# GpSimd adds pairs of softmax key blocks; TensorE takes the denominators from the sums

**Profiler page.** How to read it: one execution, slowest core, us unless ns; L and a number is a source line. 1 busy time by engine, 2 the same in 40 slices (tenths; PEclk the granted TensorE clock), 3 DMA queues, 4 the chain that set the end, 5 groups by cost and what they waited for, 6 DMA issues and landing times.

```text
span 1997.6 us, 39636 instructions
## 1 busy us (share of the span) xinstructions
PE 1789.1 (90%) x12407; PEld 835.7 (42%) x12408; DVE 1304.2 (65%) x3797; ACT 1063.2 (53%) x1898; POOL 731.8 (37%) x755
## 2 busy tenths in 40 slices
PE   5999999999999999999999999999953798999934
PEld 2223333343434333343434433343333677777723
DVE  5566677777777776777777776777555454554435
ACT  1455465555556465555556465554631566666612
POOL 1111214141423324142423324141445577777720
PEclk7999999999999999999999999999975899999955
DMA  2202203030312213030312203030114455433369
GB/s 72 64 11 54 51 24 95 8 95 11 88 26 73 66 34 99 12 88 12 87 30 70 68 31 98 1 88 1 46 35 129 137 158 163 150 109 110 102 192 321
DMA packets 130826, 155.29 MB, mean 78 GB/s; under 512 B 19678, under 2 KB 93170, under 8 KB 130688
## 3 DMA queue, kind: packets, MB, share of 16 engines
q1 hardware_dynamic: 113408, 117.76, 21.5%
q0 software_dynamic: 16896, 35.69, 5.3%
q10 hardware_dynamic: 384, 0.00, 0.0%
HBM read 65.03 MB, written 55.84 MB: 61 GB/s over the span
## 4 chain that ended last, share of the span: by engine, by line
PE 76%; DVE 10%; issue 4%; DMA 3%; SPq 3%; ACT 2%; POOL 2%; POOLq 0%; DVEq 0%; ACTq 0%
PE psum L1602 12%; PE psum L1556 12%; PE psum L1538 12%; PE psum L1575 11%; PE psum L1651 6%; PE psum L1664 5%; DVE rowmax L1182 5%; PE psum L1404 3%; PE psum L1559 2%; DMA y_scratch<-avn,d_tile 2%; PE psum L1478 2%; PE psum L1457 2%; PE psum L1444 2%; PE psum L1432 1%; PE psum L1433 1%
## 5 line engine op out<-in xcount | busy, mean ns | idle before, releaser
L1182 DVE TENSOR_REDUCE rowmax<-psum 128x1 f32<-128x512 f32 x1024 | 675.6, 682 | 240.5 <-PE psum L1602 239.7
L1602 PE MATMUL psum<-arena 128*128 128x512 bf16 x1024 | 364.6, 393 | 39.5 <-DVE rowmax L1182 33.6
L776 ACT ACTIVATE probs<-psum 128x1024 f32<-128x1024 f32 x256 | 248.2, 1021 | 263.3 <-PE psum L1559 251.5
L776 ACT ACTIVATE arena<-psum 128x1024 f32<-128x1024 f32 x256 | 247.7, 1019 | 174.2 <-PE psum L1559 174.2
L1602 PEld LDWEIGHTS psum<-arena 128*128 128x128 bf16 x1024 | 92.7, 98 | 530.1 <-DVE rowmax L1182 365.6
L599 POOL DMA_INDIRECT sorted_scratch<-rows,slot_idx x256 | 250.3, 978 | 166.6 <-DVE slot_idx L1169 91.6
L1556 PE MATMUL psum<-qk 32*128 32x512 f32 x2048 | 296.5, 649 | 1.2 <-ACT probs L776 0.7
L589 POOL CAST part<-qk 128x512 bf16<-128x512 f32 x62 | 39.0, 629 | 429.7 <-ACT qk L711 429.2
L1651 PE MATMUL psum<-qk 128*128 128x256 f32 x544 | 152.3, 404 | 24.1 <-DVE qk L1318 17.7
L1664 PE MATMUL psum<-probs 128*128 x1088 | 156.1, 288 | 0.9 <-ACT probs L844 0.5
L1664 PEld LDWEIGHTS psum<-probs 128*128 128x128 f32 x1088 | 137.5, 195 | 36.7 <-issue 33.9
(11 more groups left out here) (201 smaller groups left out, 2455.3 us busy)
## 6 DMA issues: line engine op xcount, KB each, us to landing
arena<-part SPq DMA_DIRECT2D x256, 128.0 KB, 2.7
qk<-sorted_scratch SPq DMA_DIRECT2D x136, 144.0 KB
probs<-y_scratch SPq DMA_DIRECT2D x64, 256.0 KB, 4.7
x_in<-in_x_dram SPq DMA_DIRECT2D x16, 512.0 KB, 3.6
x_res<-in_x_dram SPq DMA_DIRECT2D x16, 512.0 KB, 4.4
t_scratch<-t SPq DMA_DIRECT2D x16, 512.0 KB
arena<-t_scratch SPq DMA_DIRECT2D x8, 1024.0 KB
out_dram<-probs SPq DMA_DIRECT2D x32, 256.0 KB, 5.1
```

The lines of the kernel that those rows point to most:

```text
L776: a.activation(prob_groups[kb][:, 2 * i:2 * i + 2, :].rearrange("p s n -> p (s n)"), st_pair[i], ACT.Exp, scale=float(C) ** -0.5).then_inc ...
L1182: v.tensor_reduce(rowmax[:, half, kh, h, j:j + 1], ps[:, :], AX.X, ALU.max)\
L1602: t_.matmul(ps[:, :], qs1[:, par, h, qb * P:(qb + 1) * P], ks1[:, par, h, kh * HALF:(kh + 1) * HALF], start=True, stop=True)\
```

**Starting point.**

| item | value |
|---|---|
| time, median of 3 (lowest to highest) | 1998.08 us (1995.94 to 1999.3) |
| profiled execution, its own time | 1999.35 us |
| span of that profile | 1997.6 us |
| TensorE matmul busy | 1789.1 us (90%) |
| VectorE busy | 1304.2 us (65%) |
| ScalarE busy | 1063.2 us (53%) |
| GpSimd busy | 731.8 us (37%) |
| share of TensorE in the chain of waits that ended last | 76% |
| share of VectorE in it | 10% |

**Task.**

```python
qkv = jnp.einsum('oc,bchw->bohw', qkv_w, xn) + qkv_b[:, None, None]
qkv = qkv.reshape(B, n, 3 * hd, H, W)
q, k, v = (qkv[:, :, :hd], qkv[:, :, hd:2 * hd], qkv[:, :, 2 * hd:])
attn = jnp.einsum('bnchw,bncyx->bnhwyx', q, k) / jnp.sqrt(jnp.float32(C))
attn = jax.nn.softmax(attn.reshape(B, n, H, W, H * W), axis=-1)
av = jnp.einsum('bnhwyx,bncyx->bnchw', attn, v).reshape(B, C, H, W)
out = jnp.einsum('oc,bchw->bohw', out_w, av) + out_b[:, None, None]
return x + out
```

**Patch.** For each half, GpSimd adds the exps of key blocks 2i and 2i+1 in place (i = 0 to 3), each pair in two instructions of 1024 columns, once both blocks have been multiplied by the values. TensorE multiplies only the four sums by ones, into one accumulation per half, in two consecutive slots, where before it took eight groups in two accumulations. The shared bank is turned twice per image instead of four times, and VectorE no longer adds two parts. The ring of exps changes its order every half, and ScalarE waits for the sums before it writes over a group. TensorE adds the residual in the projection by a transpose ahead of the projection's matmul instead of a matmul with the identity behind it. The order of work in a slot on TensorE and of the copies between exps on ScalarE changes, and so does the table of slots.

```diff
-    AT = {'den1b': 0, 'q0': 2, 'k0': 3, 'q1': 4, 'k1': 6, 'rank': 5, 't2_0': 7, 'den0a': 8, 't2_1': 10, 'proj0': 11, 'proj1': 12, 'mrow1': 13, 'v0': 14, 'v1': 18, 'den0b': 16, 'z2T0': 15, 'z2T1': 19, 'logits': 20, 'zT0': 22, 'zT1': 23, 'den1a': 25, 'mrow0': 30, 'gram': 28, 'usum': 31, 'xn': 0, 'values1': 1, 'values0': 17, 'x_bias': 31, 'ln1': 10, 'z2': (12, 13, 14, 15), 'gexp': 21, 'ln0': 16, 'z': (18, 18, 20, 20), 'square': 24, 'ln_heads': 24, 'split': (0, 1, 2, 3), 'norm1': 9, 'norm0': 25, 'd16': 22, 'u': 26, 'scatter': (9, 11, 12, 14, 15, 17, 19, 21), 'max1': 12, 'max0': 29, 'kv1': 0, 'kv2': 0, 'kv3': 5, 'slot_numbers': 7, 'stats1a': 8, 'stats1b': 10, 'deviations1': 11, 'gate': (21, 23, 23, 23, 24, 24, 24, 25, 25, 26, 26, 26, 27, 27, 27, 29), 'prefix': (27, 27, 27, 28, 28, 28, 28, 30), 'stats0a': 11, 'stats0b': 16, 'deviations0': 18, 'gsum': 21, 'ss': 25, 'heads': 25, 'turn': 1, 'den_sum': 3, 'sum': (6, 10, 14, 18)}
+    AT = {'q0': 2, 'k0': 3, 'q1': 4, 'k1': 7, 'rank': 1, 't2_0': 8, 't2_1': 10, 'proj0': 11, 'proj1': 12, 'mrow1': 13, 'v0': 14, 'v1': 15, 'z2T0': 17, 'z2T1': 18, 'logits': 19, 'zT0': 23, 'zT1': 27, 'mrow0': 29, 'gram': 28, 'usum': 30, 'xn': 1, 'values1': 0, 'values0': 17, 'x_bias': 27, 'ln1': 10, 'z2': (12, 14, 15, 17), 'gexp': 20, 'ln0': 16, 'z': (19, 19, 20, 20), 'square': 22, 'ln_heads': 26, 'split': (2, 3, 5, 6), 'norm1': 6, 'norm0': 30, 'd16': 20, 'u': 23, 'scatter': (9, 11, 12, 14, 17, 17, 20, 24), 'max1': 12, 'max0': 28, 'kv1': 2, 'kv2': 4, 'kv3': 4, 'slot_numbers': 2, 'stats1a': 8, 'stats1b': 10, 'deviations1': 11, 'gate': (20, 23, 23, 23, 24, 24, 24, 24, 25, 25, 26, 26, 26, 26, 27, 29), 'prefix': (27, 27, 27, 27, 28, 28, 30, 31), 'stats0a': 11, 'stats0b': 12, 'deviations0': 17, 'gsum': 20, 'ss': 25, 'heads': 26, 'turn': 1, 'den_sum': 2, 'sum': (5, 9, 13, 19), 'den1': 5, 'den0': 21}
 
     LAG = {
-        "den1b": -1, "q0": 1, "k0": 1, "q1": 1, "k1": 1, "rank": -3, "t2_0": -2, "den0a": 0, "t2_1": -2,
-        "proj0": -1, "proj1": -1, "mrow1": 0, "v0": 1, "v1": 1, "den0b": 0, "z2T0": -2, "z2T1": -2, "logits": -2,
-        "zT0": -1, "zT1": -1, "den1a": 0, "mrow0": 1, "gram": -1, "usum": -1,
+        "den1": -1, "q0": 1, "k0": 1, "q1": 1, "k1": 1, "rank": -3, "t2_0": -2, "den0": 0, "t2_1": -2,
+        "proj0": -1, "proj1": -1, "mrow1": 0, "v0": 1, "v1": 1, "z2T0": -2, "z2T1": -2, "logits": -2,
+        "zT0": -1, "zT1": -1, "mrow0": 1, "gram": -1, "usum": -1,
     }
     SHARED = {n: (AT[n], LAG[n]) for n in LAG}
-    SUMMED = ()
+    PAIRS, SUM_PARTS = 4, 2
+    SUMMED = (0, 1, 2, 3)
...
-    DENOMINATORS = tuple((SHARED[n][0], SHARED[n][1], int(n[3]), "ab".index(n[4])) for n in ORDER if n[:3] == "den")
+    DENOMINATORS = tuple((SHARED[n][0], SHARED[n][1], int(n[3])) for n in ORDER if n[:3] == "den")
+    DEN_STEPS = ((0, (0, 1)), (1, (2, 3)))
+
+    def ring_slots(n):
+
+        slots = list(range(NKB))
+        for _ in range(n):
+            slots = slots[1::2] + slots[0::2]
+        return slots
...
-            def sum_pair(b, s):
-
-                pool.wait_ge(probs_used, 8 * b + s + 1)
-                even, odd = prob_groups[2 * (s % 4)], prob_groups[2 * (s % 4) + 1]
-                for h in (0, 2):
-                    g.tensor_tensor(even[:, h:h + 2, :], even[:, h:h + 2, :], odd[:, h:h + 2, :], ALU.add)\
-                     .then_inc(summed, 1)
+            def sum_pair(b, half, i):
+
+                n = 2 * b + half
+                pool.wait_ge(probs_used, PAIRS * n + i + 1)
+                slots = ring_slots(n)
+                even, odd = (prob_groups[slots[2 * i + k]].rearrange("p h n -> p (h n)") for k in (0, 1))
+                width = NH * HALF // SUM_PARTS
+                for c in range(SUM_PARTS):
+                    cols = slice(c * width, (c + 1) * width)
+                    last = g.tensor_tensor(even[:, cols], even[:, cols], odd[:, cols], ALU.add)
+                last.then_inc(summed, 1)
...
-                        if j == 0:
-
-                            before_half = 2 * b + half - 1
-                            if before_half >= 0:
-                                act.wait_ge(probs_used, 4 * before_half + kb // 2 + 1)
-                                act.wait_ge(den_turned, 2 * before_half + kb // 4 + 1)
+                        n = 2 * b + half
+                        if n >= 1 and kb in SUMMED:
+                            act.wait_ge(summed, len(SUMMED) * (n - 1) + SUMMED.index(kb) + 1)
+                        elif n >= 1 and kb <= PAIRS:
+                            act.wait_ge(den_ready, n)
+                        group = prob_groups[ring_slots(n)[kb]]
                         for i in range(2):
                             act.wait_ge(st_ready, 32 * b + 4 * s + j + i + 1)
-                            a.activation(prob_groups[kb][:, 2 * i:2 * i + 2, :].rearrange("p s n -> p (s n)"), st_pair[i],
+                            a.activation(group[:, 2 * i:2 * i + 2, :].rearrange("p s n -> p (s n)"), st_pair[i],
                                          ACT.Exp, scale=float(C) ** -0.5).then_inc(exp_done, 1)
+                            if i == 0:
+                                pieces(q, pair, p)
...
                         values_out(image(-1, pair, p)[0], 1)
                     if q == AT["values0"] and in_range(0, pair, p):
                         values_out(image(0, pair, p)[0], 0)
-                    for name in at_quarter(q, pair, p):
-                        if name[:3] != "den":
-                            piece(name, pair, p)
+                    if j % 2 == 1 or not in_range(0, pair, p):
+                        pieces(q, pair, p)
...
-            def turn_denominators(b, half, part_, pair, p):
-
-                n = 2 * (2 * b + half) + part_
-                ps = from_shared(f"den{half}{'ab'[part_]}", pair, p)
-
-                if positive(2 * b + half):
-                    dve.wait_ge(norm_done, 2 * b + half)
-                v.transpose(rden[:, :], ps[:, :]).then_inc(den_turned, 1)
-
-            def denominators(b, half, part_):
+            def turn_denominators(b, half, pair, p):
+
+                n = 2 * b + half
+                dve.wait_ge(den_ready, n + 1)
+                if positive(n):
+                    dve.wait_ge(norm_done, n)
+                v.transpose(rden[:, :], shared_ps[:, :]).then_inc(den_turned, 1)
+
+            def denominators(b, half):
 
                 n = 2 * b + half
                 first = rden[:, :].rearrange("p (b r) -> p b r", r=32)[:, :, 0]
-                dve.wait_ge(den_turned, 2 * n + part_ + 1)
-                if part_ == 0:
-                    v.tensor_copy(rcol[:, 0, :], first).then_inc(rden_step, 1)
-                    return
-                v.tensor_tensor(rcol[:, 1, :], rcol[:, 0, :], first, ALU.add).then_inc(rden_step, 1)
-                dve.wait_ge(rden_step, 3 * n + 2)
-                v.reciprocal(rcol[:, 2, :], rcol[:, 1, :]).then_inc(rden_step, 1)
-                dve.wait_ge(rden_step, 3 * n + 3)
+                dve.wait_ge(den_turned, n + 1)
+                v.reciprocal(rcol[:, :], first).then_inc(rden_step, 1)
+                dve.wait_ge(rden_step, n + 1)
                 v.transpose(rden[:, :].rearrange("p (b r) -> p b r", r=32),
-                            rcol[:, 2, :].unsqueeze(2).broadcast_to([P, HALF // 32, 32])).then_inc(rden_ready, 1)
+                            rcol[:, :].unsqueeze(2).broadcast_to([P, HALF // 32, 32])).then_inc(rden_ready, 1)
...
-                elif name[:3] == "den":
-                    free_shared(name, pair, p)
-                    denominators(name, b, 0)
-                    return
...
-                        t_.matmul(o, avn[:, k * P:(k + 1) * P], woT[:, :], start=True, stop=False)
-                        last = t_.matmul(o, x_res[:, k * P:(k + 1) * P], ident[:, :], start=False, stop=True)
+                        t_.transpose(o, x_res[:, k * P:(k + 1) * P], ident[:, :])
+                        last = t_.matmul(o, avn[:, k * P:(k + 1) * P], woT[:, :], start=False, stop=True,
+                                         skip_group_check=True)
...
-            def denominators(name, b, step):
-
-                half, part_ = int(name[3]), "ab".index(name[4])
-                i = 2 * part_ + step
-                if i in SUMMED:
-                    n = SUMMED.index(i) + len(SUMMED) * (2 * b + half)
-                    pe.wait_ge(summed, 2 * n + 2)
-                groups = (2 * i,) if i in SUMMED else (2 * i, 2 * i + 1)
-                for kb in groups:
-                    for h in range(NH):
-                        last = t_.matmul(shared_ps[HD * h:HD * h + HD, :], ones[:, 0:HD], prob_groups[kb][:, h, :],
-                                         start=(step == 0 and kb == groups[0]), stop=(step == 1 and kb == groups[-1]))
-                if step == 1:
-                    last.then_inc(shared_ready, 1)
+            def denominators(b, half, pairs):
+
+                n = 2 * b + half
+                slots = ring_slots(n)
```

(68 more changed lines are left out.)

**Outcome.** Change in run time: +10.5%.

The changed kernel took 2206.18 us (median of 8 runs, 2205.6 to 2214.22) against 1998.02 us before in the same comparison: 1.1052 times as long, with a 95% interval of 1.1037 to 1.1067. The forecast was 1893 us.

A forecast was written before the change was run, and what follows sets the result against it. TensorE was taken to set the pace, busy 86 of about 88 us per iteration. Savings of 7.7 + 1.3 = 9.0 us per image, 144 over sixteen, less a quarter, gave about 105 us gained: 1893 us, range 1862 to 1955.

The forecast's parts named there:

- The saving on TensorE: TensorE's path per image: 7.7 us from halved denominators and 1.3 from the residual, 9.0 us, 144 us over sixteen images.
- a quarter of the whole: Pipeline: with two PSUM banks for row tiles TensorE meets VectorE more often; a quarter given back, leaving about 105 us gained.
- The residual as a transpose: TensorE's projection: a one-pass transpose takes about 1.2 us per image, the identity matmul 2.5 or more; 1.3 us saved.
- GpSimd's load: GpSimd per image: 16 adds of 2.5 us, 40 us, with the existing 28 makes 68 of 79 us.
- mostly off the path: GpSimd's adds: each pair has about four slots; TensorE waits only if the last pair of a half is late.
- the strongest way to a slower kernel: GpSimd: adds take 4 us under contention, 96 us per iteration, TensorE stalls at denominators, about 2125 us; slower given 0.12.

**Why the prediction was wrong.**

**The main cause.** While GpSimd adds, VectorE's instructions with two SBUF tensors, and its TENSOR_SCALAR instructions on an SBUF tensor, stand still, and VectorE's queue is in order, so row maxima, scores and exps stand behind them. Not every instruction is held: the layer statistics, with one SBUF tensor, took 278 ns in the 88 executions that began inside an add, as they do elsewhere. With the adds cut to 8 columns and everything else as changed, the kernel took 1891.0 us instead of 2206.2, and VectorE's busy time fell by 1569.5 - 1277.8 = 292 us. Four small instructions make up most of that: the low part of the negated row maxima (the second of the two bf16 parts in which they go to TensorE) 139.3 to 8.3 us, two steps of rstd, the reciprocal deviation of the layer norm, 65.0 to 6.5 and 35.1 to 5.6 us, and the product with the head mask 31.5 to 4.7 us, together 246 us. In twelve of the sixteen images the largest of them ran 11.05 us once instead of 0.23, and in the one looked at TensorE idled for 10.24 us. In all, TensorE waited 128.8 us at the matmul that takes the negated maxima (under 1 us with the adds cut) and 135.3 us for row maxima (32.1 with the adds cut, 33.6 in the kernel before).

The Trainium skill, SBUF — State Buffer, section "Who interferes with whom", states that VectorE's second pair of SBUF ports is also GpSimd's: an instruction with two SBUF inputs contends with a GpSimd instruction that reads SBUF, not with one that only writes, and a `tensor_scalar` whose operands allow it can enter a two-port mode that contends with GpSimd too. The runs agree: with two memsets in place of each add, the two-input rstd and head-mask products that began inside a memset took 0.17 and 0.29 us, against 2.29 and 2.36 us inside an add, while the one-input TENSOR_SCALAR of the negated maxima took 3.56 us on average, against 0.20 us with the adds cut to 8 columns. In which mode it ran no trace shows. The row maxima, which read PSUM, took 682 ns with the adds and with them cut.

**The saving on TensorE: right, and the total partly by chance.** The forecast took 7.7 us per image for half of the denominators and gave back a quarter of the whole. The denominators fell from 246 to 127 us, and with TensorE's full count put back, in the new order and with adds of 8 columns, the kernel took 2002.1 us, 111 us more than with half of them. That the kernel with adds of 8 columns lands at 1891.0 us, next to the forecast of 1893, is in part chance: the denominators brought 111 us where 16 x 7.7 = 123 were forecast, the residual's 16 x 1.3 = 21 us cannot be seen, and the quarter that was given back happens to cover both.

**The residual as a transpose: right in kind, a little small.** 1.3 us per image were forecast. The matmuls with the identity were busy for 50.5 us and the transposes for 35.0, (50.5 - 35.0) / 16 = 1.0 us. The kernel with the full count of denominator matmuls and adds of 8 columns stands at 1.0018 times the kernel before, so this and the new order together gained nothing that can be seen.

**GpSimd's load: close.** The forecast gave 2.5 us per add and 68 us of GpSimd per iteration. An add took 2.36 us, and GpSimd was busy for 63 to 66 us of 101. TensorE waited less than 3 us in the whole run for sums, and 26 us for GpSimd in all, less than the 41 us with the adds cut to 8 columns, so GpSimd's lateness did not cost the time.

**The step that failed: "mostly off the path".** The forecast counted the adds as work on an engine with time to spare, and checked only whether GpSimd would be late. What an add does to VectorE was not priced, that is, put at nothing: the full adds cost VectorE 292 us of busy time and the kernel 315 us, against the same kernel with adds of 8 columns. Nor was the strongest way to a slower kernel the right one: it had adds of 4 us under contention and TensorE stalled at the denominators. GpSimd was not slowed; VectorE was, at other instructions.

**What the kernel before had already shown.** At the tail of its pipeline two VectorE products of 128 x 64 meet GpSimd's two 128 x 1024 instructions. In the timeline of VectorE and GpSimd of the kernel before:

```profile
1489.46 1.95 DVE L1104 TENSOR_TENSOR lg<-lg,lred 128x64 f32<-128x64 f32 x1
1496.59 1.98 DVE L1120 TENSOR_TENSOR lg<-lg,lred 128x64 f32<-128x64 f32 x1
...
1489.40 1.93 POOL L651 TENSOR_TENSOR d<-z,gsum 128x1024 f32<-128x1024 f32 x1 [0.94 <-DVE gsum L1236]
1496.56 1.93 POOL L656 TENSOR_TENSOR u<-d,rs 128x1024 f32<-128x1024 f32 x1 [5.23 <-DVE rs L1030]
```

Each took as long as the GpSimd instruction beside it; both usually take 0.22 us. The group's mean told it too, 442 ns against 225 of its neighbours of the same shape. The row maxima were the only VectorE group that the forecast drew on, and they read PSUM.

**A second cost, not priced either: the clock.** After the 10 us in which TensorE idles, its granted clock was 0.59 over the next 7 us of work; from 818 to 830 us it stood at 0.50, the lower of its two levels (1.2 GHz). Over 101 us it was 0.88, where it was 1.00 before; with adds of 8 columns it was 1.00, 1.00 and 0.98 in three windows of 79.5 us. What this cost can be estimated from TensorE's busy time. Without half of the denominators and the saving on the residual, the kernel before would be busy for 1789.1 - (246.2 - 127.1) - (50.5 - 35.0) = 1654.5 us; the changed kernel was busy for 1732.2. So by this estimate about 78 of the 315 us that the full adds cost are matmuls that ran longer, and most of the rest is TensorE waiting.

**One stalled instruction is not the cause.** With the low part of the maxima left out the kernel still took 2202.6 us, since the next VectorE instruction on SBUF, a TENSOR_SCALAR, stood for 10.65 us in its place and TensorE still waited 9.88 us behind it.

**What to carry to other kernels.**

Before work goes to GpSimd, list VectorE's instructions that will run beside it, and look in the trace for one with two SBUF tensors, or a TENSOR_SCALAR on SBUF, that overlaps a GpSimd instruction: its longest time, against its usual one, is the price of one meeting. Idle time of GpSimd is not free time when VectorE's queue is in order and feeds the engine that sets the pace. Removing one stalled instruction moved the stall to the next one here; what counts is the stretch in which GpSimd works without a gap.

**What the runs showed of the hardware that was not expected.**

- A VectorE instruction could be held to the end of a whole run of GpSimd instructions without gaps, not of one instruction: 11.05 us over four adds and a product, 10.65 us over the same run where the low part was left out and another instruction stood in its place, and 9.23 us over eight memsets and a product. By the profile's starts each of these began 0.1 to 0.7 us ahead of the run, while GpSimd was still in the indirect DMA instruction right before it. Two rstd steps in a row with two SBUF tensors each, begun inside adds, were let go at the end of the add beside them (0.87 us, then 2.29 us). But a TENSOR_SCALAR that began inside an add once stood for 8.92 us, to the end of the run. The Trainium skill, SBUF — State Buffer, section "Who interferes with whom", has the loser blocked for the whole of the other instruction; here the measured stall could last for several. Why the cases differ was not tried.
- Memsets on GpSimd, which read nothing, still held VectorE's TENSOR_SCALAR for up to 9.24 us, and the kernel with them took 2060.3 us, 169 us more than with adds of 8 columns.
